# The sixteen inverse sums of the top-16 search on VectorE instead of GpSimd

## What was changed

Of the inverse sums of TOP, the power of minus one leaves GpSimd. VectorE takes their reciprocal, between its copy of the third group of weights and its copy of the second half of the last group; it waits for the eight halving steps of GpSimd. GpSimd keeps the widening copy. The reciprocal of the phase WINDOW stays where it was and is only put into a function.

```diff
-        minus_one = sb("minus_one", [P, 1])
...
-            pool.memset(minus_one[:, :], -1.0)
...
             def over_top(p):
-                pool.wait_ge(top_halved.sem, top_halved.count(p, 8))
-                pool.tensor_tensor(over_sums[:, :, :].rearrange("p j c -> p (j c)"),
-                                   sums[:, :, :].rearrange("p j c -> p (j c)"),
-                                   minus_one[:, :].broadcast_to([P, H]), ALU.pow).then_inc(over_ready.sem, 1)
                 pool.wait_ge(over_ready.sem, over_ready.count(p))
                 dst, src = over_columns()
                 pool.tensor_copy(dst, src).then_inc(over_wide_ready.sem, 1)
...
+            def over(p):
+                dve.reciprocal(over_sums[:, :, :].rearrange("p j c -> p (j c)"),
+                               sums[:, :, :].rearrange("p j c -> p (j c)")).then_inc(over_ready.sem, 1)
+
+            def over_top(p):
+                dve.wait_ge(top_halved.sem, top_halved.count(p, 8))
+                over(p)
+
             def over_window(p):
                 dve.wait_ge(window_sums.sem, window_sums.count(p, NCH - 1))
                 dve.wait_ge(window_halved.sem, window_halved.count(p, 6))
-                dve.reciprocal(over_sums[:, :, :].rearrange("p j c -> p (j c)"),
-                               sums[:, :, :].rearrange("p j c -> p (j c)")).then_inc(over_ready.sem, 1)
+                over(p)
...
                 if kind == TOP:
                     top_16(p)
                     copy_pt(p, 2)
+                    over_top(p)
                     copy_last_pt(p, 1)
                     normalise_turned(p)
```

## The computation

```python
def _topk_cross_attn(h, ctx, w_q, b_q, w_kv, b_kv, w_co, b_co):
    ...
    scores = jnp.einsum('bqhd,bkhd->bhqk', q, k) / jnp.sqrt(jnp.float32(D)).astype(h.dtype)
    top_s, top_i = jax.lax.top_k(scores, TOPK)          # TOPK = 16, H = 16, D = 8
    attn = jax.nn.softmax(top_s, axis=-1)
    v_bh = jnp.transpose(v, (0, 2, 1, 3))
    vg = jnp.take_along_axis(v_bh[:, :, None, :, :], top_i[..., None], axis=3)
    o = jnp.einsum('bhqk,bhqkd->bqhd', attn, vg).reshape(B, L, C)
    return o @ w_co + b_co
...
x = x + h * g_mca
```

## Baseline

| what | value |
|---|---|
| time, median of 3 runs | 117.47 us (117.42 to 117.53) |
| the profiled execution: its own time | 117.55 us |
| the profiled execution: span of the slowest core | 115.8 us (all cores 114.1 to 115.8) |
| mean granted clock of that core | 0.970 |
| busy share of the span: PE, PEld, DVE, ACT, POOL | 88%, 65%, 48%, 51%, 22% |
| chain of waits, by engine | PE 57%, issue 13%, ACT 11%, POOL 9%, DVE 7% |
| granted clock in 40 slices of the span | nine tenths or more, but 6, 5, 6 tenths in the 23rd to 25th (63.7 to 72.4 us) |
| mean of one: square L573, inverse root L441, scaling L578, modulation L590 | 0.28, 0.55, 0.37, 0.46 us |
| longest wait of PE | 3.0 us, for over_wide L526 of POOL; the next single one 0.9 us |

### One profiled run, no edit

How to read it: one execution, slowest core, us unless ns; L and a number is a source line. 1 busy time by engine, 2 the same in 40 slices (tenths; PEclk the granted TensorE clock), 3 DMA queues, 4 the chain that set the end, 5 groups by cost and what they waited for, 6 DMA issues and landing times.

```text
span 115.8 us, 2373 instructions; the slowest of 8 cores (114.1 to 115.8 us)
## 1 busy us (share of the span) xinstructions
PE 101.6 (88%) x887; PEld 74.7 (65%) x895; DVE 55.9 (48%) x246; ACT 58.7 (51%) x175; POOL 26.0 (22%) x63
## 2 busy tenths in 40 slices
PE   6979999899898899999792799979899899997980
PEld 2548887679775376497451477746775586786880
DVE  6426845632324863499994104434842173003372
ACT  5523703495448732367593022574633287457760
POOL 6700201000530321008969610011001000104000
PEclk9999999999999999999999656999999999999999
DMA  3799999991000000000000000000000000000000
GB/s 101 163 307 322 318 306 352 338 329 79 0 0 3 6 0 0 0 0 0 6 6 0 0 0 0 0 0 6 0 0 0 0 6 0 0 0 8 0 0 23
DMA packets 1884, 7.75 MB, mean 67 GB/s; under 512 B 464, under 2 KB 1232, under 8 KB 1488
## 3 DMA queue, kind: packets, MB, share of 16 engines
q1 hardware_dynamic: 1728, 7.53, 20.6%
q10 hardware_dynamic: 144, 0.07, 0.2%
HBM read 7.53 MB, written 0.07 MB: 66 GB/s over the span
## 4 chain that ended last, share of the span: by engine, by line
PE 57%; issue 13%; ACT 11%; POOL 9%; DVE 7%; ACTq 0%; POOLq 0%; DVEq 0%
PE PS L806 8%; PE PS L810 7%; PE PS L982 4%; PE PS L1012 3%; POOL rstd L441 3%; PE PS L1233 3%; PE PS L961 3%; PE PS L823 3%; POOL over_sums L521 3%; ACT HT L590 2%; PE PS L1021 2%; ACT E L660 2%; DVE MX L1464 2%; PE PS L900 2%; PE PS L991 2%
## 5 line engine op out<-in xcount | busy, mean ns | idle before, releaser
L806 PE MATMUL PS<-zero_b 128*128 128x512 bf16 x60 | 19.3, 430 | 1.5 <-POOL zero_b L429 0.9
L441 POOL TENSOR_TENSOR rstd<-var_eps,minus_half 128x1 f32<-128x1 f32 x10 | 5.5, 553 | 54.4 <-ACT square L573 54.3
L1464 DVE TENSOR_REDUCE MX<-PS 128x4 f32<-128x512 f32 (+2 forms) x20 | 9.8, 544 | 6.3 <-PE PS L961 5.7
L806 PEld LDWEIGHTS PS<-zero_b 128*128 128x128 bf16 x68 | 7.4, 115 | 6.3 <-issue 3.3
L568 ACT ACT_TABLE_LOAD x8 | 10.3, 1283 | 0.1
L633 ACT ACTIVATE E<-PS,MX 128x128 f32<-128x128 f32 (+2 forms) x24 | 6.0, 341 | 7.5 <-DVE MX L1464 7.5
L982 PE MATMUL PS<-FIRST,MX 128*128 128x128 f32 (+1 forms) x48 | 7.1, 278 | 0.6 <-DVE MX L1464 0.5
L590 ACT ACTIVATE HT<-PS,AG 128x128 f32<-128x128 f32 x8 | 3.7, 457 | 7.0 <-PE PS L900 7.0
L573 ACT ACTIVATE square<-PS 128x129 f32<-128x129 f32 x9 | 2.5, 280 | 8.1 <-PE PS L810 8.1
L991 PE MATMUL PS<-FIRST,E 128*77 128x128 f32 (+1 forms) x34 | 5.6, 280 | 1.0 <-POOL E L484 0.6
L578 ACT ACTIVATE XN<-PS,rstd 128x128 f32<-128x128 f32 x9 | 3.3, 367 | 6.0 <-POOL rstd L441 6.0
(11 more groups left out here) (291 smaller groups left out, 234.6 us busy)
## 6 DMA issues: line engine op xcount, KB each, us to landing
W<-in_w SPq DMA_DIRECT2D x1, 2052.5 KB, 22.4
W<-in_w SPq DMA_DIRECT2D x1, 1920.0 KB, 13.1
W<-in_w SPq DMA_DIRECT2D x1, 1600.0 KB, 17.0
W<-in_w SPq DMA_DIRECT2D x1, 768.0 KB, 7.4
W<-in_w SPq DMA_DIRECT2D x1, 320.0 KB, 5.7
W<-in_w SPq DMA_DIRECT2D x1, 192.0 KB, 4.5
W<-in_w SPq DMA_DIRECT2D x1, 128.0 KB, 2.3
TABLES<-in_tables SPq DMA_DIRECT2D x1, 128.0 KB, 13.0
```

Of the source, the lines that this page charges most:

```text
L441: pool.tensor_tensor(rstd[:, :], var_eps[:, :], minus_half[:, :], ALU.pow).then_inc(rstd_done.sem, 1)
L806: pe.matmul(bank(at, 0, 512), zero_b[:, :].broadcast_to([P, P]), zero_b[:, :].broadcast_to([P, 512]), start=True, stop=True)
L1464: dve.tensor_reduce(MX[:, c, :], bank(c, 0, CH * n).rearrange("p (h k) -> p h k", h=CH), AX.X, ALU.max, negate=True).then_inc(max_done.sem, 1)
```

## Forecast, written ahead of the run

It took TensorE's in-order wait for the sixteen inverse sums to lie wholly on the path that sets the end. 117.47 - 2.25 (wait) - 2.2 (clock) = 113.0 us, between 112.3 and 114.6 us.

## Measured

Run time went down by 3.8%.

| | before | after |
|---|---|---|
| time, median of 4 runs | 117.45 us | 113.18 us |
| ratio to before, 95% interval | | 0.9623 (0.9603 to 0.9644) |
| span of the slowest core | 115.8 us | 111.4 us |
| mean granted clock, lowest and highest of the 8 cores | 0.965 to 0.980 | 1.000 on each |
| wait of TensorE for `over_wide` | 2.98 us | 0.67 us |

A forecast was written before the change was run, and what follows sets the result against it.

The forecast's parts named there:

- The wait: TensorE's transpose of the inverse sums starts near 62.25 us instead of 64.49 us: 2.25 us earlier, about 0.75 us of wait left.
- The moved copy: VectorE's last weights' copy moves back 0.25 us, to about 62.25 us, and costs nothing behind the transpose.
- The clock: Behind the transpose, TensorE's clock stays at 2.4 GHz instead of half: at most 2.6 us to win, 2.2 us taken.
- The two terms: The shorter wait of TensorE, 2.25 us, and the clock kept up behind it, 2.2 us.
- The step that was too simple: Other waits of TensorE, at most 0.9 us, left the clock at nine tenths; so about 0.75 us should keep 2.4 GHz.
- a fall forecast as all or nothing: If the clock falls all the same behind the transpose, only the wait's term is left: 115.2 us.
- falls of the clock at later places: Clock stays low here and falls at two later places, 2.2 us each: about 119.6 us; chance of slower 0.02.

## Afterwards

### Why the prediction was right, and where a step was too simple

The main cause of the gain: TensorE executes in order, and its transpose of the sixteen inverse sums waited 2.98 us for GpSimd's power of 2.93 us. VectorE's reciprocal of the same 16 columns takes 0.24 us, so the wait shrank to 0.67 us, and TensorE's clock, which the long wait had let fall from 2.4 to 1.2 GHz (granted clock 0.50) for up to 6.8 us, stayed at 2.4 GHz (1.00). The two halves weigh about the same: 2.3 us by the wait, and 2.26 us by the clock, measured with eleven matmuls of zeros that filled the wait of the kernel before and left everything else in place (115.42 us against 117.68 us).

- The prediction named 113.0 us within 112.3 to 114.6 us; measured were 113.18 us.
- The wait: it forecast 2.25 us, with 0.75 us of wait left, by lining up what VectorE and GpSimd do ahead of the transpose. The traces show 2.98 - 0.67 = 2.31 us.
- The moved copy: it said that putting VectorE's last weights' copy 0.25 us later costs nothing. Measured against the sums it came 0.15 us later. That copy (0.36 us) starts at 61.98 us and is over before the transpose starts at 62.46 us, so it held.
- The clock: it forecast 2.2 us, with 2.6 us as the most, because the norm's steps do not shrink; the last 0.4 us it took off by judgement, for matmuls that turn into waiting. From the transpose to the first matmul of the GLU (the feed-forward layer behind the norm) the slowest core needed 6.67 us before and 4.32 us after, 2.35 us less, and the chain of waits there did move from TensorE's filling matmuls to the norm. Filling the wait alone gave 2.26 us.
- The two terms on the two slowest cores add up to 4.66 us, and the medians differ by 4.3 us. The slowest core of the kernel after had its sums 0.29 us later than that of the kernel before (61.06 and 60.77 us); with it the sum is 4.37 us, and the spans differ by 4.4 us. No term of the prediction held this. Within one execution the cores have their sums at times up to 1.2 us apart (59.89 to 61.06 us in the kernel after); why is not shown. So that both terms were sized a little low and the time still came within 0.2 us is in part luck.
- The step that was too simple is the inference that waits of 0.9 us or less elsewhere left the clock alone, so one of 0.75 us would too, with a fall forecast as all or nothing (115.2 us if it comes). Its evidence was thinner than it looked. The wait of 0.9 us is that of the first matmul of the program, for the zeros that GpSimd writes, with no work ahead of it; the longest one between matmuls, the wait for the sums apart, was 0.6 us. These are the two in the kernel before (total, times, longest):

```profile
PE PS L806 <- POOL zero_b L429: 0.9, 1, 0.9
PE PS L910 <- ACT HT L590: 1.5, 3, 0.6
```

The inference held for 0.67 us: in the three executions of 112.90 to 113.22 us no core had a mean clock below 0.996. But the margin is thin, and the fall is a matter of chance on each core. With the reciprocal put behind VectorE's last copy the wait was 1.03 us; 6 of 32 core executions (one core in one execution) had a mean clock below 0.99, and the time was 113.37 us with none and 114.70 us with three in an execution. With an unread power of eight of the sixteen sums on GpSimd the wait was 1.62 us, and it was 24 of 32 and 115.24 us; the same kernel with the wait filled by matmuls of zeros took 114.07 us. With an unread power of all sixteen (2.88 us) it was 77 of 80, and in the kernel before (2.98 us) 159 of 160, but some of them for 3.4 us instead of 6.8 us.
- That falls of the clock at later places might make it slower did not happen in the profiled execution, where the mean clock was 1.000 on all eight cores.

That who computes the inverses hardly matters was shown by leaving the reciprocal in place and letting GpSimd take an unread power of the sixteen sums as well: 117.42 us, 0.3% under the kernel before (0.9970, 0.9957 to 0.9982). Of this 0.3 us, 0.10 us is a shorter wait (2.88 us); what the rest is stays open.

The Trainium skill, TensorE: Matmul & The Clock Gate, Part 1, in its table of the idle and the busy state gives the array's clock as 1.2 and 2.4 GHz, and says that the hardware's watch on activity runs freely and does not start with the kernel, so that the moment of a change varies from run to run. The traces agree: where the clock fell it stood at 0.50, and cores with the same wait differ (core 1 of the kernel before 3.4 us at half clock, core 4 6.8 us). That this free running is why some cores escape is not shown by any run here.

### What to carry to other kernels

A wait of TensorE can cost twice: its own length, and then half clock for the work behind it, here 1.0 to 1.3 us on a core for 3.4 us at half clock and 2.2 to 2.4 us for 6.8 us. Whether a wait of about 1 us brings the second cost is a chance on each core; 0.67 us did not. Look for a long wait just ahead of a dent in the granted clock, core by core, and price both; where the wait can't be shortened, matmuls of zeros in it get the second part back (2.26 us here). On eight cores the slowest one decides, so even a wait that lowers the clock on one core in five shows in the time.

### What the runs showed of the hardware

- GpSimd's power took 2.93 us on 128x16, 1.67 us on 128x8 and 0.55 us on 128x1 (there the power of minus one half, the norm's inverse root), about 0.16 us for each further column; VectorE's reciprocal of 128x16 took 0.24 us. The Trainium skill, VectorE: DVE Perf Modes, First, the fixed hardware budget, says that VectorE's pipe has iterative divide operations in hardware for the reciprocal; no run here looks inside the operation.
- The clock of TensorE fell after waits as short as 1.03 us, on 6 of 32 core executions; with the wait at 0.67 us it was 1.000 on all eight cores of the profiled execution. A fall in the kernel with the 1.62 us wait held for 3.4 us (core 2: half clock through 64.5 to 67.5 us), as long as the shorter ones of the kernel before. The fall does not come at a fixed point of the wait: in the kernel before it came 1.3 us ahead of the end of the wait on core 5 (at 62.5 us, with the wait ending at 63.76 us) and 1.3 us behind it on core 1 (at 65.2 us, after 63.95 us).
- Matmuls of zeros kept the clock up: with eleven of them (2.56 us) in a wait of 3.0 us it was 0.995 or more on all eight cores in all four executions.
